# Decoupled cross-attention: x and ctx read by columns and split by VectorE, without transposes on TensorE

### What does this kernel compute?

```python
# x (32, 256, 640), ctx (32, 256, 1024): the last 8 rows of ctx are image tokens
q = heads(x @ w_q)                                    # 20 heads of 32
k, v = heads(ctx[:, :248] @ w_k), heads(ctx[:, :248] @ w_v)
k_ip, v_ip = heads(ctx[:, 248:] @ w_k_ip), heads(ctx[:, 248:] @ w_v_ip)
out_text = softmax(q @ k.T / sqrt(32)) @ v
out_ip = softmax(q @ k_ip.T / sqrt(32) + mask_of_boxes) @ v_ip
return merge(out_text + out_ip) @ w_out + b_out + x
```

### What was edited?

The host lays x and ctx out by columns, so that a DMA brings 128 columns of a block on 128 partitions and all rows along them. The transposes and ScalarE's rounding of them go. VectorE makes both parts from SBUF: x at step 9 between the rest of `("q", 4)` and the sums, ctx at the end of step 9. Its order in step 0 changes too: the rest of `("q", 0)` comes before the shifts are spread into `stacked`. Both loads are issued in step 1.

```diff
     WORK = [
-        [("ctxT", 0), ("q", 0), ("ctxT", 1), ("ctxT", 2), ("ctxT", 3)],
+        [("q", 0)],
         [("k", 0)],
...
-        [("q", 4), ("k", 4), ("xT", 0), ("xT", 1), ("xT", 2)],
+        [("q", 4), ("k", 4)],
     ]
-    AHEAD_OF_EXP = [1, 0, 0, 0, 0, 0, 0, 0, 0, 0]
-    AHEAD_OF_LOGS = [3, 1, 0, 1, 0, 1, 0, 1, 0, 1]
-    DVE_WORK = [WORK[0][:-2], WORK[0][-2:] + WORK[1], *WORK[2:-1], WORK[-1][:-1]]
-    AHEAD_OF_SUMS = [1, 2, 0, 1, 0, 1, 0, 1, 0, 1]
+    AHEAD_OF_LOGS = [1, 1, 0, 1, 0, 1, 0, 1, 0, 1]
+    AHEAD_OF_SUMS = [1, 1, 0, 1, 0, 1, 0, 1, 0, 1]
+    X_PARTS = ((0, 3), (3, 5))
+    C_PARTS = ((0, 2), (2, 4), (4, 6), (6, 8))
...
-                        if s == 0 and cur and not first(b) and not last(b):
-                            sp.wait_ge(acc_full, item_number(b - 1, ("xT", 2)) + 1)
-                            sp.dma_start(x_in[:, :, :], in_blocks(x[b + 1])).then_inc(x_loaded, 16)
                         if s == 1 and cur and not last(b):
-                            sp.wait_ge(acc_full, item_number(b, ("ctxT", 3)) + 1)
-                            sp.dma_start(ctx_in[:, :, :], in_blocks(ctx[b + 1])).then_inc(ctx_loaded, 16)
+                            sp.wait_ge(x_lo_done, len(X_PARTS) * (b + 1))
+                            sp.dma_start(x_in[:, :, :], x_cols[b + 1]).then_inc(x_loaded, 16)
+                            sp.wait_ge(c_lo_done, len(C_PARTS) * (b + 2))
+                            sp.dma_start(ctx_in[:, :, :], ctx_cols[b + 1]).then_inc(ctx_loaded, 16)
...
+                def split_x(b):
+                    dve.wait_ge(x_loaded, 16 * (b + 1))
+                    if not first(b):
+                        dve.wait_ge(acc_full, item_number(b - 1, ("q", CHUNKS - 1)) + 1)
+                    for at, end in X_PARTS:
+                        nc.vector.tensor_copy(xT_hi[:, at:end, :], x_in[:, at:end, :]).then_inc(x_hi_done, 1)
+                    for n, (at, end) in enumerate(X_PARTS):
+                        dve.wait_ge(x_hi_done, len(X_PARTS) * b + n + 1)
+                        nc.vector.tensor_tensor(xT_lo[:, at:end, :], x_in[:, at:end, :],
+                                                xT_hi[:, at:end, :].bitcast(F32), ALU.subtract).then_inc(x_lo_done, 1)
+                def split_ctx(load, items):
+                    dve.wait_ge(ctx_loaded, 16 * (load + 1))
+                    if started(items):
+                        dve.wait_ge(acc_full, items)
+                    for ahead in (0, 2):
+                        for at, end in C_PARTS[ahead:ahead + 2]:
+                            nc.vector.tensor_copy(cT_hi[:, at:end, :], ctx_in[:, at:end, :]).then_inc(c_hi_done, 1)
+                        for n, (at, end) in enumerate(C_PARTS[ahead:ahead + 2], ahead):
+                            dve.wait_ge(c_hi_done, len(C_PARTS) * load + n + 1)
+                            nc.vector.tensor_tensor(cT_lo[:, at:end, :], ctx_in[:, at:end, :],
+                                                    cT_hi[:, at:end, :].bitcast(F32), ALU.subtract) \
+                                .then_inc(c_lo_done, 1)
...
-                        if s >= 2:
-                            for item in items[:AHEAD_OF_SUMS[s]]:
-                                split_lo(b, turn, item)
...
+                        for item in items[:AHEAD_OF_SUMS[s]]:
+                            split_lo(b, turn, item)
+                        if s == STEPS - 1 and cur and not last(b):
+                            split_x(b + 1)
                         got = chunk_at(b, turn, s, 6, prev, cur)
...
                         for item in items[AHEAD_OF_SUMS[s]:]:
                             split_lo(b, turn, item)
+                        if s == STEPS - 1 and cur and not last(b):
+                            split_ctx(b + 2, item_number(b, ("k", CHUNKS - 1)) + 1)
...
-                    if item == ("q", 0) and not first(b):
-                        late = (acc_free, {DB - 1: item_number(b - 1, ("xT", 2)) + 1})
+                    if item == ("q", 0):
+                        late = (x_lo_done, {at: len(X_PARTS) * b + n + 1 for n, (at, _) in enumerate(X_PARTS)})
                     if item == ("k", 0):
-                        late = (acc_free, {2 * g: item_number(b, ("ctxT", g)) + 1 for g in range(4)})
+                        late = (c_lo_done, {at: len(C_PARTS) * (b + 1) + n + 1 for n, (at, _) in enumerate(C_PARTS)})
```

More of the change, by code:

```diff
@@ L41, in started, with decoupled_cross_attention @@
     return not isinstance(count, int) or count > 0
-def decoupled_cross_attention(nc, x, ctx, boxes, w_q, w_k, w_v, w_k_ip, w_v_ip, w_out, b_out, grid, ident,
-                              key_rows, out):
+def decoupled_cross_attention(nc, x, boxes, w_q, w_k, w_v, w_k_ip, w_v_ip, w_out, b_out, x_cols, ctx_cols, ip_cols,
+                              grid, ident, key_rows, out):
     B, S, D = x.shape
-    C = ctx.shape[2]
-    DB, CB = D // P, C // P
+    DB, CB = x_cols.shape[2], ctx_cols.shape[2]
     DH = D // HEADS
@@ L63, in decoupled_cross_attention @@
     assert ROWS + DH == P and SHIFTS + 2 * IP == DH
-    assert QB == 2 and DH == 32 and S == 256 and D % P == 0 and C % P == 0 and B % 2 == 0
+    assert QB == 2 and DH == 32 and S == 256 and D % P == 0 and B % 2 == 0
     WORK = [
-        [("ctxT", 0), ("q", 0), ("ctxT", 1), ("ctxT", 2), ("ctxT", 3)],
+        [("q", 0)],
         [("k", 0)],
@@ L88, in decoupled_cross_attention @@
     HI_ITEMS = sum(item[0] != "v" for item in ORDER)
-    SETUP = ([("ctxT", g) for g in range(4)] + [("k_ip", c) for c in range(CHUNKS)] + [("xT", g) for g in range(3)]
-             + [("v", tb, half) for half in range(2) for tb in range(QB)])
+    X_PARTS = ((0, 3), (3, 5))
+    C_PARTS = ((0, 2), (2, 4), (4, 6), (6, 8))
+    SETUP = [("k_ip", c) for c in range(CHUNKS)] + [("v", tb, half) for half in range(2) for tb in range(QB)]
     SETUP_HI = sum(item[0] != "v" for item in SETUP)
@@ L94, in decoupled_cross_attention @@
     RING = 3
-    assert ITEMS % RING == 0
+    assert len(SETUP) % RING == 0
     ROWS_K_IP, ROWS_V_IP, ROWS_Q = CB, 2 * CB, 2 * CB + DB
     ROWS_K, ROWS_V = ROWS_Q + CB, ROWS_Q + 2 * CB
-    SETUP_WORK = [*[("i", i) for i in range(4)]]
-    for item, rows in ((4, 10), (5, 13), (6, 16), (7, 18), (8, 19), (9, 19), (10, 19), (11, 20), (12, 25), (13, 29)):
+    SETUP_WORK = []
+    for item, rows in ((0, 8), (1, 11), (2, 14), (3, 17), (4, 20)):
         SETUP_WORK += [("r", r) for r in range(sum(kind == "r" for kind, _ in SETUP_WORK), rows)] + [("i", item)]
-    SETUP_WORK += [("i", 14), ("i", 15)]
+    SETUP_WORK += [("r", 20), ("x", 0), ("r", 21), ("r", 22), ("r", 23), ("i", 5)]
+    SETUP_WORK += [("r", 24), ("r", 25), ("r", 26), ("r", 27), ("i", 6), ("r", 28), ("i", 7), ("i", 8)]
     assert (CB, DB) == (8, 5)
@@ L111, in item_number, with bank @@
         return len(SETUP) + ITEMS * b + ORDER.index(item)
-    def bank(item):
-        return (len(SETUP) + ORDER.index(item)) % RING
+    def bank(turn, item):
+        return (ITEMS * turn + ORDER.index(item)) % RING
     def hi_count(b, item):
@@ L180, in decoupled_cross_attention @@
         wv_hi, wv_lo = sb("wv_hi", [P, CB, D], F32R), sb("wv_lo", [P, CB, D], F32R)
-        x_in = sb("x_in", [P, QB, D])
-        ctx_in = sb("ctx_in", [P, QB, C])
+        x_in = sb("x_in", [P, DB, S])
+        ctx_in = sb("ctx_in", [P, CB, S])
         xT_hi, xT_lo = sb("xT_hi", [P, DB, S], F32R), sb("xT_lo", [P, DB, S], F32R)
@@ L207, in decoupled_cross_attention @@
         wo_hi, wo_lo = wq_hi, wq_lo
-        wo_stage = ([ctx_in[:, :, :].rearrange("p t c -> p (t c)")[:, n * D:(n + 1) * D] for n in range(3)]
-                    + [x_in[:, n, :] for n in range(2)])
-        attn_in = [x_in[:, :, :].rearrange("p t d -> p (t d)"), v[:, :, :].rearrange("p t d -> p (t d)")]
+        wo_stage = ([ctx_in[:, :, :].rearrange("p n s -> p (n s)")[:, n * D:(n + 1) * D] for n in range(3)]
+                    + [x_in[:, :, :].rearrange("p n s -> p (n s)")[:, n * D:(n + 1) * D] for n in range(2)])
+        attn_in = [x_in[:, :, :].rearrange("p n s -> p (n s)"), v[:, :, :].rearrange("p t d -> p (t d)")]
         attn_hi = [t[:, 0:DB, :].rearrange("p c q -> p (c q)") for t in (xT_hi, cT_hi)]
@@ L248, in decoupled_cross_attention @@
         mask_step = sem("mask_step")
-        ctx_ip_loaded, ctx_loaded, x_loaded = sem("ctx_ip_loaded"), sem("ctx_loaded"), sem("x_loaded")
+        ctx_loaded, x_loaded = sem("ctx_loaded"), sem("x_loaded")
+        x_hi_done, x_lo_done, c_hi_done, c_lo_done = (sem(name) for name in (
+            "x_hi_done", "x_lo_done", "c_hi_done", "c_lo_done"))
         v_ip_saved, v_ip_loaded = sem("v_ip_saved"), sem("v_ip_loaded")
@@ L281, in _ @@
             def _(sp):
-                for n in range(QB):
-                    sp.dma_start(ctx_in[:, n, :], ctx[n * B // QB:(n + 1) * B // QB, TEXT:S, :]) \
-                        .then_inc(ctx_ip_loaded, 16)
+                sp.dma_start(ctx_in[:, :, :], ip_cols).then_inc(ctx_loaded, 16)
```

(85 more changed lines are left out.)

### Where does the old version spend its time?

The page is one execution under the profiler, slowest core; times in us unless marked ns, Lnnn a source line. Parts: engine busy times, 40 slices in busy tenths (PEclk is TensorE's granted clock), DMA queues, the critical chain, the costliest instruction groups (busy, mean ns, idle before and its releaser), DMA issues.

```text
span 2384.3 us, 55133 instructions
## 1 busy us (share of the span) xinstructions
PE 2240.4 (94%) x18056; PEld 2092.1 (88%) x18056; DVE 1243.1 (52%) x2853; ACT 1356.2 (57%) x4308; POOL 280.4 (12%) x1000
## 2 busy tenths in 40 slices
PE   7899999999999999999999999999999999699999
PEld 6889888888888888888889888888888888589999
DVE  7555555555555555555545555555555555433333
ACT  6566666666666666666656666666666666521111
POOL 0100000000000000000000000000000000033332
PEclk8999999999999999999999999999999999889999
DMA  8566656666666666656666666666665665456665
GB/s 269 95 102 104 107 99 102 107 103 101 103 108 103 101 103 107 102 102 104 92 100 100 101 101 109 104 100 104 107 104 101 102 108 76 85 195 228 231 220 187
DMA packets 180575, 284.80 MB, mean 119 GB/s; under 512 B 13984, under 2 KB 116512, under 8 KB 180288
## 3 DMA queue, kind: packets, MB, share of 16 engines
q1 hardware_dynamic: 171584, 260.23, 59.6%
q10 hardware_dynamic: 8704, 20.97, 2.2%
HBM read 112.72 MB, written 42.60 MB: 65 GB/s over the span
## 4 chain that ended last, share of the span: by engine, by line
PE 84%; DMA 7%; DVE 3%; issue 2%; ACT 2%; SPq 1%; DVEq 0%; ACTq 0%; POOL 0%
PE acc L733 50%; DMA stacked<-qk 7%; PE scoresT L859 6%; PE scores L733 6%; PE scoresT L733 6%; PE pv L813 6%; PE scores L844 5%; PE scoresT L829 3%; PE acc L746 2%; SPq L333 1%; DVE wk_lo L584 1%; ACT qk L462 1%; DVE cT_lo L626 0%; ACT cT_hi L462 0%; DMA x_in<-in_L_xattn_w_out_dram 0%
## 5 line engine op out<-in xcount | busy, mean ns | idle before, releaser
L484 ACT ACTIVATE scores<-scores,neg_max 128x248 f32<-128x248 f32 x1280 | 563.9, 441 | 78.9 <-DVE neg_max L648 74.5
L535 ACT ACTIVATE probsT<-scoresT 128x1024 f32<-128x1024 f32 x320 | 330.9, 1034 | 228.7 <-PE scoresT L859 228.6
L733 PE MATMUL acc<-cT_hi,wk_hi 128*128 128x248 f32 (+1 forms) x1320 | 385.9, 292 | 6.7 <-DVE wk_lo L584 5.0
L733 PE MATMUL acc<-cT_lo,wk_hi 128*128 128x248 f32 (+1 forms) x1320 | 380.3, 288 | 0.0
L733 PE MATMUL acc<-cT_hi,wk_lo 128*128 128x248 f32 (+1 forms) x1320 | 380.0, 288 | 0.0
L648 DVE TENSOR_REDUCE neg_max<-scores 128x4 f32<-128x992 f32 x320 | 377.7, 1180 | 0.0
L733 PE MATMUL acc<-wv_hi,cT_hi 128*128 128x320 f32 x1056 | 340.9, 323 | 0.7 <-DVE xT_lo L601 0.6
L733 PE MATMUL acc<-wv_hi,cT_lo 128*128 128x320 f32 x1056 | 326.6, 309 | 0.0
L733 PE MATMUL acc<-wv_lo,cT_hi 128*128 128x320 f32 x1056 | 326.4, 309 | 0.0
L389 POOL TENSOR_TENSOR shift<-neg_max,logs 128x8 f32<-128x8 f32 x320 | 65.1, 203 | 1806.0 <-ACT logs L499 1806.0
L733 PEld LDWEIGHTS acc<-cT_hi,wk_hi 128*128 128x128 f32 x1320 | 263.1, 199 | 14.1 <-DVE cT_lo L626 6.6
(11 more groups left out here) (93 smaller groups left out, 4379.1 us busy)
## 6 DMA issues: line engine op xcount, KB each, us to landing
stacked<-qk SPq DMA_DIRECT2D x480, 256.0 KB, 5.9
ctx_in<-in_ctx_dram SPq DMA_DIRECT2D x32, 1024.0 KB, 5.0
x_in<-in_x_dram SPq DMA_DIRECT2D x32, 640.0 KB, 6.8
attn_dram<-attnT SPq DMA_DIRECT2D x160, 128.0 KB, 5.9
spare<-in_x_dram SPq DMA_DIRECT2D x32, 640.0 KB, 5.3
out_dram<-spare ACTq DMA_DIRECT2D x32, 640.0 KB, 6.9
x_in<-attn_dram SPq DMA_DIRECT2D x16, 640.0 KB, 7.1
v<-attn_dram SPq DMA_DIRECT2D x16, 640.0 KB, 6.7
```

What stands on the lines that cost most here:

```text
L484: ins = nc.scalar.activation(scores[:, h, 0:TEXT], scores[:, h, 0:TEXT], ACT.Exp, bias=neg_max[:, r, 0, h:h + 1], accum_out=sums[:, r, 0, ...
L535: nc.scalar.activation(probsT[:, t, :, :], scoresT[:, :, :], ACT.Exp).then_inc(probsT_done, 1)
L733: mm = nc.tensor.matmul(to, stationary(s_part, n), moving(m_part, n), start=(n == 0 and s_part == 0 and m_part == 0), stop=(n == blocks - ...
```

### What were the times without the change?

| | |
|---|---|
| measured | 2387.87 us (2385.32 to 2390.43) |
| profiled execution, span | 2384.3 us |
| busy: PE / PEld / DVE / ACT / POOL | 94% / 88% / 52% / 57% / 12% |
| chain that ended last | PE 84%, DMA 7%, DVE 3%, ACT 2%; of it PE acc L746 (the transposes) 2%, DMA stacked<-qk 7% |
| transposes (L746) in the trace | 528 of ctx, 320 of x |
| one seam between batches, 1311.60 to 1314.10 us | PE busy 0.03 of 2.50 us |
| the same seam, 1316 to 1320 us | granted clock 0.60; 1.00 from 1320 |
| mean of small operations | sums 182 ns, logs 219 ns, qk hi 377 ns, qk lo 417 ns, keys of the image tokens 165 ns |

### What did the forecast say?

TensorE was taken to set the pace inside a batch, and a chain through other engines at the seam between batches; +3.3 us at each of 31 seams, some 100 us, gave 2490 us, range 2435 to 2535.

### Did it help?

The edit cost 4.9% of the run time.

The changed kernel takes 2505.35 us (median of 4 runs, 2502.2 to 2506.87) beside 2388.29 us of the kernel before on the same chip: ratio 1.0493, 95% interval 1.0476 to 1.0509. It is slower by 117 us.

What follows compares the result with a forecast made beforehand.

Steps and rivals of the forecast that it cites:

- The transposes gave nothing: Inside the seam between batches: 26 transposes a batch, about 3.4 us of TensorE, are removed, but the chain there stays.
- The rival: At 31 seams: copies land early enough, splits fit VectorE's idle time; 5.4 us gained each, about 2220 us; chance 0.12.
- The copies leave late: At the seam, behind VectorE's split of x: copies of the last keys leave 2.2 us late.
- The order behind the landing: After the copies land, queries, shifts and transposed scores take 0.8 + 1.2 + 0.7 us before the next keys.
- The split of ctx and the maxima at about the same moment: In the seam: the split of ctx, 4 to 5 us, delays the next maxima to about when the keys start.
- 3.3 us for all 31 seams: Between batches: the next keys start 3.3 us later at each of 31 seams, some 100 us in all.

### Why was the prediction right?

It said 2490 us, slower, with 2435 to 2535 as the range; 2505.35 us were measured, 117 us above the kernel before instead of some 100. The mechanism held; that the number came within 15 us is in part luck, since its terms missed in both directions, as told below.

**Main cause.** The change takes the transposes of x and ctx off TensorE at a place where TensorE waits anyway, and lengthens the chain that it waits for. Between two batches the last keys are split, copied by DMA, and only when they have landed may ScalarE round the first queries of the next batch. The change puts VectorE's split of x ahead of that chain, and the rest of the first queries ahead of the spreading of the shifts (the softmax offsets that VectorE copies into `stacked`); the transposed scores wait for these, and the next keys stand behind them in TensorE's order. The distance from the last old key matmul to the first new one grew from 11.10 to 14.04 us in the traced pair of seams, and from 11.86 to 15.34 us in the mean of 29. With only VectorE's order changed, the shifts spread first and the split of ctx put behind the maxima, the same work took 2383.67 us beside 2390.19 of the kernel before. So it is the order on VectorE, with the amount of work unchanged, that costs 122 us. The work is not free even so: in the kernel with both orders the new keys wait for shifts that are spread right behind the split of ctx.

**The transposes gave nothing: right.** The forecast let them go without a gain, as they stood inside the seam. 26 of them, about 3.4 us a batch, left TensorE, and its busy time fell from 2240.4 to 2184.6 us, but none of it showed. Even with all splits of x and ctx left out after the first batch, the kernel took 2427.38 us, 39 us more than before. The rival, with the copies in time and the splits in idle time, had 5.4 us gained at each seam, 2220 us; its own terms, 3.4 us of transposes and 2.5 us of stall, make 5.9 us, some 2205 us. The kernel with both orders changed comes closest to its condition, since its new keys do not wait for the copies, and its seam is only 0.87 us shorter than before (10.99 beside 11.86 us in the mean).

**The copies leave late: right, but smaller.** I had them 2.2 us late; in the trace they leave 2.53 us after the last key matmul began instead of 1.25, so 1.3 us late. The split of x took 2.35 us from 1438.40 to 1440.75, where I had 2.6 to 3.3 and reckoned with 3.0, and the small operations behind it 1.2 us instead of 1.4. VectorE's copy of 512 elements from SBUF took 0.42 us beside 0.68 for the subtraction of as many, and of 768 elements 0.55 beside 0.95. The Trainium skill, page "VectorE: DVE Perf Modes", section "Mode 2×_2P — use both read ports for one tensor", says that a copy within SBUF can move two elements a cycle even in fp32, and that a subtraction of two tensors cannot; by these rows the trace agrees: 256 elements more cost the copy 0.13 us and the subtraction 0.27.

**The order behind the landing: right, but larger.** I added 0.8 + 1.2 + 0.7 us for the queries, the shifts and the transposed scores; 3.18 us were measured between the start of the queries' rounding and the new keys, beside 1.65 before. The 0.7 us is about what the four matmuls of the transposed scores took in the kernel before (0.67 us); here they took 1.22 us at a granted clock of 0.50, and the keys started 1.02 us behind them (1452.45 to 1453.47). Putting the shifts first again, nothing else, gave 2417.11 us, 88 us less than the changed kernel. Work and order do not add up as two separate prices: the shifts' place is worth 88 us with the splits there, while the kernel without the splits, with the shifts in their late place, is only 39 us slower than before. How much of these 39 us that place costs was not run.

**The split of ctx and the maxima at about the same moment: right.** The split took 3.84 us (1441.86 to 1445.70) where I had 4 to 5. It holds back the maxima and with them ScalarE's exponentials, behind which ScalarE rounds the first queries. The exponentials ended and the scores behind them began at 1448.97, the copies' wait ended at 1450.29. Because the two chains meet at that rounding within 1.3 us, taking work off one of them ahead of it does little: moving the split of x behind the last keys' split, so that the copies left earlier, gave 2515.55 us, 10 more than the changed kernel.

**What the sum missed: the third seams.** I took 3.3 us for all 31 seams. Twenty-two of them grew by 2.8 us in the mean; every third, nine in all, where the loop over three batches turns, by 4.9 (13.37 to 18.23 us). There VectorE is idle for some microseconds with nothing that the profile shows as a cause (5.76 us in the traced one), and the split of ctx stands ahead of this idle time, so that split and idle time add up before the maxima. With the split behind the maxima the third seams fell to 14.13 us, while the others stayed at 14.07. Against my 3.3 us that is 9 times 1.6 us more, about 14, beside 22 times 0.5 less, about 10, and 10 us outside the seams: together the 14 us by which the traced growth of 116.5 us exceeds my 31 times 3.3.

**Outside the seam.** About 0.3 of the 3.76 us per batch lie behind the seam, in the matmuls of the next batch's first keys: 4.27 us before, 4.62 after, without a wait, at a granted clock of 0.755 and 0.652. My sum had no term for it. From there to the batch's last key the two kernels take the same 45.91 us.

**What stays open.** No run here keeps the clock up across the seam, so that the lower clock is the cause of the slower first keys is read from the rows and not tested. Nor was the loop's turn removed to see the seams without it.

### What carries over to other kernels?

Work taken off the busiest engine is worth its time only where that engine does not wait; read the seam, not the busy share. When work moves to an idle engine, ask what stands behind it in that engine's order: here one place in VectorE's order was worth 88 us, and total idle time (VectorE was 52% busy) said nothing of it. The largest wait in a list need not be the one to mend: with the split of ctx moved behind the maxima 131 us of TensorE's wait for the exponentials went away, and the seams of two batches in three did not move, since a second chain ended 1.3 us later.

### What did the runs show of the hardware that was not expected?

At each turn of the loop VectorE stood idle without a releaser in the profile: in the traced turns 4.25 us before, 5.76 us after, and 3.46 us with the split of ctx moved behind the turn. It came at each of the nine turns (medians 4.41, 5.63 and 3.44 us). The Trainium skill, page "Runtime: NRT & Kernel Launch", section "Instruction fetch mechanics", says that a taken branch to a target outside the loaded pages holds the engine until the page is fetched; the place, once per three batches, fits that, but no run here isolates it.

After the seam's idle time TensorE ran slowly although it had work. In the seam of the kernel after it was busy for 0.21 of the 4.70 us from 1444.3 to 1449, still at a granted clock of 1.00; from 1450.1 to 1454 us the clock is 0.50, the 1.2 GHz level, and key matmuls take 0.41 instead of 0.28 us until 1455.8. So a seam costs a little more than its length: the 24 matmuls of the first keys took 4.62 us in the mean after and 4.27 before. The kernel with both orders changed meets the same low clock: behind the first, its matmuls of new keys take 0.39 to 0.42 us until 1499.5, and the 24 take 4.67 us in the mean.
